# Layer-normalising the first context batch one stage earlier, with two chunks of squares on ScalarE

### Which function is being tuned?

```
def _L0_xattn_ref(x, latents, mask, ...):          # x: context 32x1500x128, latents 32x56x128
    xn = layernorm(x, ln_x_g, ln_x_b)
    ln = layernorm(latents, ln_l_g, ln_l_b)
    q = ln @ W_q
    kv = jnp.concatenate([xn @ W_kv, ln @ W_kv], axis=1)
    ...                                             # split into heads
    qn = rmsnorm(q, q_gamma) * SCALE
    kn = rmsnorm(k, k_gamma)
    sim = jnp.einsum('bhid,bhjd->bhij', qn, kn)
    sim = jnp.where(full_mask[:, None, None, :], sim, neg)
    attn = jax.nn.softmax(sim, axis=-1)
    out = jnp.einsum('bhij,bhjd->bhid', attn, v)
    return out @ W_out + b_out
```

### What was edited?

- The zero fill of `att` moves from the start of the context's stage to the start of the norm's block.
- The ten loads are counted by three semaphores: the norm waits for three (`loads`), GpSimd for six others (`later`) before it folds the gammas and makes the first square, and the mask has its own (`mask_in`). Context batch 0 is issued ahead of the mask, `W_out` and `b_out`.
- In the latents' block the squares of chunks 2 and 3 move from GpSimd to ScalarE. VectorE takes the statistics of context batch 0 there, GpSimd its moments and eight tiles of its normalisation, ScalarE its root and four tiles. GpSimd turns the mask into `negmask` there too.
- In the context's stage statistics, moments, roots and normalisation begin at batch 1; the pipeline begins at step 1, and its semaphore counts are lowered by one batch (most of those lines are cut below).

```diff
@@ -911,7 +911,7 @@
         qk = sb("qk", [P, NT, 4, DH])
         sq = sb("sq", [P, 2, TPC, 4, DH])
         floor = sb("floor", [P, 1])
-        loads = core.sem("bq_loads")
+        loads, later, mask_in = (core.sem(f"bq_{n}") for n in ("loads", "later", "mask_in"))
         first_qkv, first_qk, first_v, first_sq, filled = (core.sem(f"bq_{n}") for n in "qkv qk v sq filled".split())
         FIRST = 2 * TPC
 
@@ -921,14 +921,15 @@
             sp.dma_start(w[:, 1:3, :], d["L0_xattn_W_kv"].rearrange("i (k o) -> i k o", k=2)).then_inc(loads, 16)
             for h in range(HB):
                 for m, name in enumerate(("L0_xattn_q_gamma", "L0_xattn_k_gamma")):
-                    sp.dma_start(gam[h * DH:(h + 1) * DH, m:m + 1], d[name].rearrange("(p a) -> p a", a=1)).then_inc(loads, 16)
-            sp.dma_start(wout[:, :], d["L0_xattn_W_out"]).then_inc(loads, 16)
-            sp.dma_start(bout[:, :], d["L0_xattn_b_out"].partition_broadcast(T2)).then_inc(loads, 16)
-            sp.dma_start(mask8[:, :, :], d["mask_BxS2_bk0"].rearrange("b (p k) -> p b k", k=KT)).then_inc(loads, 16)
-            for n in range(NX0):
+                    sp.dma_start(gam[h * DH:(h + 1) * DH, m:m + 1], d[name].rearrange("(p a) -> p a", a=1)).then_inc(later, 16)
+            sp.dma_start(xc[:, 0, :, :], context_in(core)[0]).then_inc(ctx_loads[0], 16)
+            sp.dma_start(mask8[:, :, :], d["mask_BxS2_bk0"].rearrange("b (p k) -> p b k", k=KT)).then_inc(mask_in, 16)
+            sp.dma_start(wout[:, :], d["L0_xattn_W_out"]).then_inc(later, 16)
+            sp.dma_start(bout[:, :], d["L0_xattn_b_out"].partition_broadcast(T2)).then_inc(later, 16)
+            for n in range(1, NX0):
                 sp.dma_start(xc[:, n, :, :], context_in(core)[n]).then_inc(ctx_loads[n], 16)
 
-        ALL = 10 * 16
+        ALL = 3 * 16
 
         def square(pool, c, done):
             tiles = qk[:, c * TPC:(c + 1) * TPC, :, :]
@@ -940,12 +941,13 @@
             pool.memset(floor[:, :], 1e-8)
             pool.memset(mv_ext[:, :, DH:VW], HINV)
             pool.memset(vl[:, :, :, DH:VW], 1.0).then_inc(filled, 1)
+            pool.memset(att[:, :, :], 0.0)
             pool.wait_ge(loads, ALL)
             pool.tensor_scalar(gw[:, :, :], w[:, 1:3, :], lng[:, 0:1], None, ALU.mult)
             pool.tensor_scalar(bias[:, :], core.ones[:, :], lng[:, 1:2], HINV, ALU.mult, ALU.mult)
+            pool.wait_ge(later, 6 * 16)
             pool.tensor_scalar(gam[:, 0:1], gam[:, 0:1], gam[:, 1:2], float(DH) ** -0.5, ALU.mult, ALU.mult)
             pool.wait_ge(filled, 2)
-            pool.tensor_scalar(negmask[:, :, :], mask8[:, :, :], -NEG, NEG, ALU.mult, ALU.add)
             pool.wait_ge(first_qk, TPC)
             square(pool, 0, first_sq)
 
@@ -994,12 +996,15 @@
             inv = sb2("inv", [P, NT, 4])
             qT = sb2("qT", [P, B, LP])
             kT = sb2("kT", [P, B, LP])
+            xstats = sb2("xstats", [KP, KT, 6])
+            xtotal, xapart, xwithin, xrstd, xshift = (sb2(f"x{n}", [KP, KT]) for n in "total apart within rstd shift".split())
             ps = psum2("ps", [P, 8, 512])
-            names = "mean m mkt mktc qkv taken sq ss root inv unit turned keptq keptk wide lat".split()
+            names = "mean m mkt mktc qkv taken sq ss root inv unit turned keptq keptk wide lat xstats xmoments xroot xrstd xshift".split()
             s = {n: core.sem(f"bw_{n}") for n in names}
             widened = [core.sem(f"bw_widened{h}") for h in range(HB)]
             latted = [core.sem(f"bw_latted{h}") for h in range(HB)]
             QB = 3
+            XA = 4
 
             def wide_out(c, h):
 
@@ -1071,10 +1076,26 @@
                 @block.gpsimd
                 def _(pool):
                     square(pool, 1, s["sq"])
-                    for c in range(2, NC):
-                        pool.wait_ge(s["taken"], 2 * (c - 1) * TPC)
-                        pool.wait_ge(s["ss"], c - 1)
-                        square(pool, c, s["sq"])
+                    pool.wait_ge(mask_in, 16)
+                    pool.tensor_scalar(negmask[:, :, :], mask8[:, :, :], -NEG, NEG, ALU.mult, ALU.add)
+                    mean, sums = xstats[:, :, 1::3], xstats[:, :, 2::3]
+                    pool.wait_ge(s["xstats"], 1)
+                    pool.tensor_tensor(xapart[:, :], mean[:, :, 0], mean[:, :, 1], ALU.subtract).then_inc(s["xmoments"], 1)
+                    pool.tensor_tensor(xtotal[:, :], mean[:, :, 0], mean[:, :, 1], ALU.add)
+                    pool.tensor_tensor(xwithin[:, :], sums[:, :, 0], sums[:, :, 1], ALU.add).then_inc(s["xmoments"], 1)
+                    pool.wait_ge(s["xmoments"], 2)
+                    pool.tensor_tensor(xapart[:, :], xapart[:, :], xapart[:, :], ALU.mult).then_inc(s["xmoments"], 1)
+                    pool.wait_ge(s["xmoments"], 3)
+                    pool.tensor_scalar(xapart[:, :], xapart[:, :], D / 4.0, None, ALU.mult).then_inc(s["xmoments"], 1)
+                    pool.wait_ge(s["xmoments"], 4)
+                    pool.tensor_tensor(xwithin[:, :], xwithin[:, :], xapart[:, :], ALU.add).then_inc(s["xmoments"], 1)
+                    pool.wait_ge(s["xrstd"], 1)
+                    pool.tensor_tensor(xshift[:, :], xtotal[:, :], xrstd[:, :], ALU.mult).then_inc(s["xshift"], 1)
+                    pool.wait_ge(s["xshift"], 1)
+                    pool.tensor_scalar(xshift[:, :], xshift[:, :], -0.5, 1.0, ALU.mult, ALU.add).then_inc(s["xshift"], 1)
+                    pool.wait_ge(s["xshift"], 2)
+                    for t in range(KT - XA):
+                        pool.tensor_scalar(xc[:, 0, t, :], xc[:, 0, t, :], xrstd[:, t:t + 1], xshift[:, t:t + 1], ALU.mult, ALU.add)
 
                 @block.scalar
                 def _(act):
@@ -1102,12 +1123,24 @@
                         act.wait_ge(s["lat"], c + 1)
                         act.activation(*lat_out(c, 1), ACT.Copy).then_inc(latted[1], 1)
 
+                    def squares(c):
+                        act.wait_ge(s["taken"], 2 * (c - 1) * TPC)
+                        act.wait_ge(s["ss"], c - 1)
+                        act.activation(sq[:, c % 2, :, :, :], qk[:, c * TPC:(c + 1) * TPC, :, :], ACT.Square).then_inc(s["sq"], 1)
+
+                    def first_context(tiles):
+                        act.wait_ge(s["xshift"], 2)
+                        for t in tiles:
+                            act.activation(xc[:, 0, t, :], xc[:, 0, t, :], ACT.Identity, bias=xshift[:, t:t + 1],
+                                           scale=xrstd[:, t:t + 1])
+
                     take(0)
                     take(1)
                     root(0)
                     take(2)
                     take(3)
                     root(1)
+                    squares(2)
                     take(4)
                     take(5)
                     keep(0)
@@ -1117,11 +1150,16 @@
                     act.activation(mkT[:, :], ps[:, 0, 0:D], ACT.Copy).then_inc(s["mktc"], 1)
                     root(2)
                     keep(1)
+                    squares(3)
                     evict(0)
+                    act.wait_ge(s["xmoments"], 5)
+                    act.activation(xrstd[:, :], xwithin[:, :], ACT.Sqrt, bias=core.eps_ln[0:KP, :], scale=1.0 / D).then_inc(s["xroot"], 1)
                     root(3)
                     keep(2)
+                    first_context(range(KT - XA, KT - XA + 2))
                     evict(1)
                     keep(3)
+                    first_context(range(KT - XA + 2, KT))
                     evict(2)
                     evict(3)
                 @block.vector
@@ -1168,9 +1206,15 @@
                     unit(1)
                     keep(0)
                     total(2)
+                    ve.wait_ge(ctx_loads[0], 16)
+                    for t in range(KT):
+                        last = ve.bn_stats(xstats[:, t, :], xc[:, 0, t, :])
+                    last.then_inc(s["xstats"], 1)
                     keep(1)
                     unit(2)
                     total(3)
+                    ve.wait_ge(s["xroot"], 1)
+                    ve.reciprocal(xrstd[:, :], xrstd[:, :]).then_inc(s["xrstd"], 1)
                     evict(0)
                     unit(3)
                     keep(2)
@@ -1225,9 +1269,9 @@
 
     def steps(parts):
 
-        for k in range(B + 6):
-            for lag, part in parts:
-                if 0 <= k - lag < B:
+        for k in range(1, B + 6):
+            for lag, part, *first in parts:
+                if (first[0] if first else 0) <= k - lag < B:
                     part(k - lag)
 
     with nc.Block() as block:
@@ -1243,7 +1287,7 @@
         def _(pool):
 
             fills = [(sc[:, buf, KT, :], NEG) for buf in range(3)] + [(top[96:P, buf, :], NEG) for buf in range(2)]
-            fills += [(plat[:, :], 0.0), (mixT[:, :, :], 0.0), (att[:, :, :], 0.0)]
+            fills += [(plat[:, :], 0.0), (mixT[:, :, :], 0.0)]
             for m, (tile, value) in enumerate(fills):
                 if m:
```

(63 more changed lines are left out.)

### What does the profiler show before the change?

How to read it: one execution, slowest core, us unless ns; L and a number is a source line. 1 busy time by engine, 2 the same in 40 slices (tenths; PEclk the granted TensorE clock), 3 DMA queues, 4 the chain that set the end, 5 groups by cost and what they waited for, 6 DMA issues and landing times. The chain is left out here.

```text
span 1163.1 us, 21432 instructions
## 1 busy us (share of the span) xinstructions
PE 976.2 (84%) x7919; PEld 726.4 (62%) x7919; DVE 970.8 (83%) x1835; ACT 686.2 (59%) x1465; POOL 609.7 (52%) x831
## 2 busy tenths in 40 slices
PE   8889998487699999999999888591678787878796
PEld 5556655164699999999999756440233333646655
DVE  6989999958699999999997466777999999677575
ACT  5577765044466666666666455376656566267563
POOL 5600000012898888888885332101999999325370
PEclk8599988798799999999999999895798998889989
DMA  4000000021311211221200010000100000000001
GB/s 79 1 2 1 1 1 1 1 61 62 142 43 67 80 71 65 80 73 65 78 28 1 1 25 1 1 1 29 42 1 0 1 0 1 1 1 3 2 0 33
DMA packets 22717, 33.31 MB, mean 29 GB/s; under 512 B 9189, under 2 KB 17845, under 8 KB 22613
## 3 DMA queue, kind: packets, MB, share of 16 engines
q1 hardware_dynamic: 22101, 31.89, 8.4%
q10 hardware_dynamic: 512, 0.05, 0.0%
HBM read 31.02 MB, written 0.92 MB: 27 GB/s over the span
## 5 line engine op out<-in xcount | busy, mean ns | idle before, releaser
L2415 POOL TENSOR_TENSOR m_h_in<-m_dtu,xT 128x896 f32<-128x896 f32 x64 | 132.0, 2089 | 56.1 <-ACT xT L2436 56.1
L825 DVE SCALAR_TENSOR_TENSOR l0r_u<-l0r_u,l0r_a_col 128x1024 f32<-128x1024 f32 x110 | 136.2, 1279 | 5.0 <-ACT l0r_u L732 4.9
L2492 DVE TENSOR_TENSOR_SCAN m_hs<-msp_da,m_h_in 128x896 f32<-128x896 f32 x64 | 129.0, 2017 | 5.9 <-ACT msp_da L2454 5.3
L1255 POOL TENSOR_TENSOR bl_sc<-bl_sc,bl_topall 125x1456 f32<-125x1456 f32 x32 | 105.3, 3290 | 50.3 <-ACT bl_topall L1418 50.3
L732 ACT ACTIVATE l0r_u<-l0r_pu 128x512 f32<-128x512 f32 x218 | 109.4, 637 | 29.5 <-PE l0r_pu L632 29.1
L632 PE MATMUL l0r_pu<-l0r_xs,l0r_eb 32*128 32x256 f32 x896 | 108.2, 462 | 6.0 <-ACT l0r_u L732 3.9
L938 POOL MEMSET bq_lT<- 128x256 f32 x1 | 0.3, 312 | 191.6 <-POOLq L550 191.6
L1492 PEld LDWEIGHTS bl_pS<-b_qw,bl_xcT 128*125 128x125 f32 x768 | 99.1, 189 | 0.2
L632 PEld LDWEIGHTS l0r_pu<-l0r_xs,l0r_eb 32*128 32x128 f32 x896 | 74.5, 210 | 38.5 <-ACT l0r_u L732 27.8
L1492 PE MATMUL bl_pS<-b_qw,bl_xcT 128*125 128x112 f32 x768 | 98.4, 271 | 0.0
L2374 PE MATMUL msp_py<-m_hc,ident 128*128 128x448 f32 x192 | 92.5, 612 | 3.2 <-DVE mg_gT L2483 3.2
(11 more groups left out here) (412 smaller groups left out, 2374.8 us busy)
## 6 DMA issues: line engine op xcount, KB each, us to landing
b_xc<-in_ctx SPq DMA_DIRECT2D x16, 750.0 KB
bl_more<-in_ctx SPq DMA_DIRECT2D x16, 750.0 KB
x_tm<-in_x SPq DMA_DIRECT2D x1, 896.0 KB, 8.6
cw_cT<-in_ctx_headT SPq DMA_DIRECT2D x1, 896.0 KB, 4.5
out_dram<-x_tm SPq DMA_DIRECT2D x4, 224.0 KB, 2.5
l0r_xr<-in_x SPq DMA_DIRECT2D x4, 192.0 KB, 4.7
w_up<-in_L_ffn_w SPq DMA_DIRECT2D x1, 512.0 KB, 4.0
w_down<-in_L_ffn_w SPq DMA_DIRECT2D x1, 512.0 KB, 5.2
```

The source lines that it names most:

```text
L825: ve.scalar_tensor_tensor(state(c, i, r), prev, a_col[:, :], state(c, i, r), ALU.mult, ALU.add).then_inc(s["step"], 1)
L1255: pool.tensor_tensor(sc[0:KP, n % 3, :, :], sc[0:KP, n % 3, :, :], over(topall[0:KP, n % 2, :].unsqueeze(1), [KP, KT + 1, QR]), ALU.subtra ...
L2415: pool.tensor_tensor(h_in[:, n % NI, :, :], dtu[:, k % 2, :, :], both_halves(bs[:, n % NB, :]), ALU.mult).then_inc(s["db"], 1)
L2492: ve.tensor_tensor_scan(hs[:, n % NS, :, :].rearrange("p h q -> p (h q)"), da[:, n % 2, 0:H2 * CH], h_in[:, n % NI, :, :].rearrange("p h q ...
```

### How fast was the old version?

| | |
|---|---|
| time, median of 3 | 1165.86 us (1164.53 to 1169.74) |
| profiled execution, its own time | 1164.89 us |
| span of that execution | 1163.1 us |
| busy: TensorE, VectorE, ScalarE, GpSimd | 84%, 83%, 59%, 52% of the span |
| norm of the latents (l0p) | 238.4 to about 260.5 us of the span |
| latents' block (bw) | about 260.6 to 287.5 us |
| context's stage (bl), its first instruction | 287.8 us |
| TensorE busy, 395 to 480 us (inside the context's stage) | 85.00 of 85.00 us |
| TensorE busy, 290 to 303 us | 4.36 of 13.00 us, granted clock 0.51 |

### What was predicted before the run?

The prediction took a serial chain of statistics, moments, root, normalising and transpose to bound the context's stage start, with TensorE busy throughout later. 8.3 + 2 = 10.3 us gave 1155.5 us; it predicted 1155.8 us, 80% range 1152 to 1161.

### Did it help?

Faster: a run takes 0.8% less time than it did.

The changed kernel takes 1158.83 us (median of 16 runs, 1151.47 to 1167.69) against 1168.11 us for the kernel before (16 runs). The ratio is 0.992, with a 95% interval of 0.9902 to 0.9938: faster by 9.3 us, the interval being 7.2 to 11.4 us. The profiled execution took 1154.43 us.

The account below looks back on a forecast made before the run.

Parts of the forecast that it names:

- 2 us in the latents' block: Latents' block: squares moved to ScalarE free 2.9 us, batch 0's statistics mostly fit a wait, normalising costs 0.5 us.
- The start of the context's stage, 8.3 us: Context's stage start: batch 0 arrives normalised, so ScalarE's first eviction comes at about 292.2 us instead of 300.54.
- The squares moved to ScalarE, 2.9 us freed: Latents' block: VectorE no longer waits out GpSimd's squares of chunks 2 and 3, freeing some 2.9 us.
- The statistics of batch 0 in the latents' block: Latents' block: 2.4 us of statistics mostly fit VectorE's 2.2 us wait at 270.9; ScalarE's normalising costs about 0.5 us.
- The order of the loads: Norm: W_out and b_out, queued behind context batch and mask, likely land near 257 us, when GpSimd's first square ran anyway.
- The way to a slower end: Norm: W_out and b_out land near 272 us, GpSimd's first square slips 15 us, time about 1171 us.
- The shorter list of loads that the norm waits for: Norm: gives nothing, since ScalarE's own first use of the loads followed directly on its earlier work.

Follow-up runs that it names:

- the one with filler: The changed kernel plus 14 throwaway 128x128 matrix products between TensorE's transposes and key products of the first context batch; 1159.31 us, one execution only.

### Why was the prediction right, and which of its terms were not?

Forecast were 1155.8 us, 0.9% below the 1165.86 us known then, made of 8.3 us at the start of the context's stage and 2 us in the latents' block. Measured are 1158.83 us against 1168.11 us, a ratio of 0.992 (0.8% less). The main cause is as forecast: the first context batch reaches its stage normalised, so that the stage is 7.3 us shorter (363.4 to 356.1 us) of 8.2 us saved in the three stages touched. That it is this, and not the moved squares, two runs show: with the squares on ScalarE alone the context's stage stayed at 363.8 us, and with the early normalisation but the squares on GpSimd it was 356.4. What these runs do not separate from it is the moved zero fill of `att`, by an estimate from the trace 1.15 of the 8.1 us by which the first eviction (ScalarE's first copy of a transposed batch) comes earlier.

- **The start of the context's stage, 8.3 us.** The forecast took the serial chain that is left once batch 0 needs no normalising: batch 1's statistics, moments and root, then the first eviction. The mechanism held, and the eviction did come 8.1 us earlier. The forecast did not name the fill, which stood ahead of GpSimd's first moments before: they started 3.72 us behind the stage's start, and 2.57 us in the changed kernel. Of the 8.1 us, 0.85 us went again in the key products, which ran at a mean granted clock of 0.58 and took 4.89 us (3.60 before), because TensorE now finishes its transposes at once and waits 3.7 us. With throwaway products in that wait the keys took 2.89 us and the stage 355.2 us. The forecast had counted the wait before and not the new, shorter one.
- **The squares moved to ScalarE, 2.9 us freed.** The mechanism held: VectorE's product fell from 2.92 to 1.22 us and its maximum from 1.34 to 0.16 once GpSimd's squares were gone. The size was off: moving the squares alone shortened the latents' block by 5.2 us (27.2 to 21.95). TensorE had been kept waiting 2.83 us for the product (1.13 with the squares moved) and then ran its next products at a granted clock of 0.61 instead of 1.00 (4.44 us instead of 2.75).
- **The statistics of batch 0 in the latents' block.** The forecast was that their 2.4 us would mostly fit a wait of 2.2 us on VectorE, and that ScalarE's share of the normalising would cost 0.5 us. This step failed. The wait was itself a result of the slow products: with the squares alone moved it was 0.50 us. Beside that run's 21.95 us, the block with the early normalisation took 23.9 to 24.5 us in the three profiles with the moved squares on ScalarE, 2.0 to 2.6 us more. Some 2.3 us too little freed and some 2 us too little paid cancelled, by luck: the net was 2.7 us, forecast 2.
- **The order of the loads.** The forecast gave it nothing, as most likely: `W_out` and `b_out` would land about 18.5 us into the norm, in time for GpSimd's first square. This step failed too. `b_out` landed 21.5 us into the norm, because the issue of `W_out` was held 12.09 us behind the context batch and the mask. GpSimd's first square slipped by 3.4 us, of which 1.6 were slack, and the norm became 1.8 us longer. With `W_out` and `b_out` issued first it was 22.2 us again. The way to a slower end, 15 us lost if these two loads shared the queue with all the context batches, did not come.
- **The shorter list of loads that the norm waits for** gave GpSimd its first fold 9.3 us earlier in the norm (3.1 us into it instead of 12.4) and the norm nothing, as forecast: ScalarE's first use of the loads still followed its earlier work.

In sum, by the trace: 7.3 + 2.7 - 1.8 = 8.2 us, against 9.3 us (7.2 to 11.4) by the runs. By the runs either part alone (squares on ScalarE alone, ratio 0.9974; early normalisation with the squares on GpSimd, 0.9966) brings a third to under a half of what both bring, so the moved squares are a real second cause. By the trace the early normalisation, with the moved fill, brings more without the squares: 6.4 of the 8.2 us. How the remaining microsecond divides between the three stages and chance in the untouched parts, which varied from 237.7 to 243.6 us ahead of the norm and from 510.5 to 515.0 us behind the context's stage in these profiles, stays open.

### What carries over to other kernels?

Here a serial head at the start of a stage that one engine binds throughout was paid almost in full (8.1 us at the first eviction, 7.3 us in the stage), and moving its work into the stage before was worth it even though it costs there: 7.3 us, a part of them from the moved fill, for 2.0 to 2.6. Price such a move against the stage as it will be, not as it is: the idle time that the new work was to fill had been made by the very wait that the same change removed. And keep loads that something waits for ahead of large or finely cut ones in an issue order; here the issue itself was held for 12 us.

### What did the runs show of the hardware that was not expected?

**The issuing engine was held for 12 us by what it had issued before.** Behind one 750 KB load and a 46.9 KB mask cut into runs of 12 bytes, the next issue lasted 12.09 us (0.59 us where it stood ahead of them). In the other order the context loads behind the mask were the ones held, 13.36 us for three. Which of the two, the large load or the finely cut one, holds the issue no run separates.

**VectorE stood still for GpSimd's whole instruction, not for a share of it.** With a square on GpSimd ending at 275.13 us a 128x16 maximum, 0.16 us by itself, ended at 275.16; in another run the pair was 274.27 and 274.30. Reductions beside a square were not slowed (1.22 us). It went the other way too: in the changed kernel a 125x12 scaling on GpSimd, 0.25 us in the context's stage, took 1.34 us beside a product of VectorE.

```profile
274.22 1.34 POOL L1089 TENSOR_SCALAR bw_xapart<-bw_xapart 125x12 f32<-125x12 f32 x1
274.22 1.23 DVE L1182 TENSOR_TENSOR bq_qk<-bq_qk,bw_inv 128x1024 f32<-128x1024 f32 x1
```

The Trainium skill, in "SBUF — State Buffer", section "SBUF: two separate sides", calls the port pair that VectorE and GpSimd share an exclusive lock, which a VectorE instruction with two SBUF inputs contends for; the trace agrees with these numbers.

**A wait of a few us can cost TensorE more than the wait.** Behind 3.73 us of waiting 24 products took 4.89 us, behind 0.60 us 2.89; behind 2.83 us and eight transposes, eight products took 4.44, behind 1.13 us and the same transposes 2.75. The windows of the changed kernel and then of the one with filler, over the transposes with the wait and over the keys (the third number from the end is the granted clock):

```profile
286.10:291.30 5.20, 1.47 (x12) 1.27 (x12) 4.74 (x24) 2.40 (x5) 3.09 (x15) 0.75 0.50 139
291.30:296.30 5.00, 4.89 (x24) 4.70 (x24) 1.21 (x2) 2.69 (x6) 4.94 (x14) 0.58 0.52 178
```

```profile
287.40:292.60 5.20, 4.60 (x40) 4.43 (x40) 4.74 (x24) 2.40 (x5) 3.07 (x15) 1.00 0.32 89
292.60:295.60 3.00, 2.89 (x24) 2.69 (x24) 0.99 (x2) 2.45 (x6) 2.96 (x7) 1.00 0.79 248
```

With TensorE busy through the wait the clock stayed at full speed (2.4 GHz); without, it fell towards the half (1.2 GHz) for most of the keys. The length of the last wait does not settle it alone: in the latents' block waits of 1.76, 1.79 and 1.80 us at the same place, in the changed kernel, with throwaway products later on and with `W_out` and `b_out` issued first, were followed by products at a granted clock of 1.00, 1.00 and 0.51.
